# A new order for the expert loop of a cross-attention and expert-retrieval kernel

## The chip, the cores and the metric

The kernel runs on one core of a Trainium2 chip: TensorE for matmuls, VectorE, ScalarE, POOL (GpSimd) for a few helpers, and SyncE, from whose queue all DMAs go. The metric is the device time of one execution in microseconds, the median of several.

## What is computed

Eight tiles of 128 tokens. Each goes through a gated cross-attention (not touched by this change) and then through an expert layer. For one tile, with `h` the layer's hidden row (128 wide):

```python
scores, idx = lax.top_k(sim, 8)                    # 8 heads, 2 sides, 45 keys each
all_scores = sx[..., :, None] + sy[..., None, :]   # 64 pairs a head
sc, pk = lax.top_k(all_scores, 8)
indices = take_along_axis(ix * 45 + iy, pk)        # 64 experts a token, of 2048
z = einsum('btd,bthkd->bthk', h, down_embed[indices])
z = silu(z * softmax(sc))
out = einsum('bthk,bthkd->btd', z, up_embed[indices])
x = x + tanh(g_ffn) * out
```

## The kernel before, in words

No row of the embeddings is gathered by DMA. For a tile, `inner` computes the product of `h` with all 2048 experts on TensorE (`z`, f32), which is split into three bf16 parts (`part_z` on ScalarE copies a part, `take_off` on TensorE subtracts it). An expert number is cut into a low part (7 bits, 0 to 127) and a high part (4 bits, 0 to 15). The 128 partitions carry two halves ("sides") of a tile: the pair j and its partner in the other half.

* `gather` (L1113) picks z: for each of 64 pairs three matmuls 128x32, with a one-hot of the low part (`pick_r`, made by `mask_rows` from a broadcast of all low parts) as weights. Each result has 32 columns, 16 high parts for each side. `select_z` (L842) multiplies them by the one-hot of the high part, `pick_hi` (`mask_hi`), reads PSUM directly in eight pieces, sums (`z_k`), and multiplies by the probability (`act_in`). ScalarE takes the tanh of it (`tanh_act`).
* `weights` (L857) makes the weight of each pair from it, in three bf16 parts, and spreads them over the high parts as `wt_hi`, with the four quarters of `pick_k` (`mask_k`), the one-hot of the low part the other way round, in between.
* `scatter` (L1128) is the reverse of the gather: 192 matmuls of 128x32 with `pick_k` as weights and `wt_hi` moving, in four quarters; ScalarE copies each quarter to `wt_e` (`take_wt`, L547). `combine` (L1148) multiplies `wt_e` by `up_embed`, sixteen f32 matmuls of 256 columns. `finish` (L879) on VectorE adds the residual and lets SyncE store.
* `layer_up`, the SiLUs, `layer_down` and `similarities` belong to the tile two ahead; `top_keys` and `top_experts` on VectorE search its best experts (8 maxima at a time), and the end of `top_experts` computes the expert numbers from them: one-hots of the picked positions times the key numbers (`chosen`), a sum (`side_i`), the number (`expert_u`), its parts (`part_u`), and `lo_bf`, the low part in bf16. SyncE stores `lo_bf` to memory and reads it back broadcast to all partitions, 2 MB (L322).

The order on every engine is written out by hand: each engine has a function `experts(t)`, called for t = -1 and 0 in full, for 1 to 5 as a hardware loop, and for 6 and 7 in full. In `experts(t)`, tile t is weighted, scattered and combined, tile t+1 goes through inner and gather, tile t+2 through layer_up to top_experts. Engines meet at counting semaphores (`wait_ge`, `reuse`). A step waits where it stands, and everything behind it on its engine waits as well. SyncE's queue per pass: two stores of `lo_bf`, the broadcast, the store of the output.

Ahead of it stands the attention loop, for which POOL multiplies k by a head mask (L387), and VectorE finds an inverse root in small steps: `qk_var`, `qk_bits`, `root` (L668 to L676). POOL's setup ends with three iotas (L377 to L379).

## Time and profile before

| what | before |
|---|---|
| median of 3 runs | 454.16 us (450.62 to 455.48) |
| the profiled execution | 453.15 us, span 451.3 us |
| busy, share of the span | TensorE 85%, VectorE 82%, ScalarE 45%, POOL 10% |
| DMA | 27.88 MB, mean 62 GB/s |
| chain that ended last | VectorE 47%, TensorE 27%, issue 16%, ScalarE 6% |

Times in rows are microseconds unless they are marked ns. L12 is line 12 of the kernel. Names such as `area`, `bank` and `wide` are big shared buffers: `bank` and `wide` are PSUM (banks 0 to 3, and 4 to 7), `area` holds many tiles, so the line says which. PE is TensorE, PEld its weight loads, DVE VectorE, ACT ScalarE. A row of the timeline gives start, duration, instruction and, in brackets, how long its engine was idle before and what ended that. "issue" in the chain is time in which the engine waited for nothing that is shown. A group's start-to-start time is a little less than the sum of its durations, because ends overlap.

### The profile page before, as it was taken

To read this page: it belongs to the slowest core of one execution; us is meant where nothing else is said; L and a number is where in the kernel's file an instruction comes from. 1 tells how busy PE (TensorE), PEld (TensorE's weight loads), DVE (VectorE), ACT (ScalarE), POOL (GpSimd) and SP (SyncE) were. 2 spreads that over 40 slices of the span, in tenths; PEclk is the share of its full clock that TensorE was granted. 3 is DMA by queue.
4 is the path that set the end of the run, shared out by engine and by line. 5 is a ranking of instruction groups with operands and counts; after the bars stand their busy time and mean duration, and the time that the engine had idled before them with its cause. 6 is when DMAs were issued, how large, how long until landed. Compare 5 with 4: busy or idle time off the path is not lost.

```text
span 451.3 us, 12461 instructions
## 1 busy us (share of the span) xinstructions
PE 382.2 (85%) x4780; PEld 321.8 (71%) x4780; DVE 369.8 (82%) x1222; ACT 202.1 (45%) x436; POOL 47.3 (10%) x57
## 2 busy tenths in 40 slices
PE   0867899889988987519899989989989999977996
PEld 0635677657666877319789779779879889875895
DVE  4777987886885547897999999998999999999760
ACT  1224256345344634614824924815815816606321
POOL 2542143043044000000000000000000000000000
PEclk9979989998898998659998999998998989988899
DMA  7314342000000000323005005005004013022000
GB/s 227 88 26 137 110 156 67 1 17 17 1 0 1 0 2 2 129 91 159 3 2 200 3 3 199 0 1 197 0 25 174 0 48 151 0 94 106 4 14 13
DMA packets 14659, 27.88 MB, mean 62 GB/s; under 512 B 4770, under 2 KB 12964, under 8 KB 13476
## 3 DMA queue, kind: packets, MB, share of 16 engines
q1 hardware_dynamic: 14628, 27.46, 17.3%
q8 instruction: 20, 0.33, 0.3%
q14 instruction: 11, 0.09, 0.1%
HBM read 26.28 MB, written 1.18 MB: 61 GB/s over the span
## 4 chain that ended last, share of the span: by engine, by line
DVE 47%; PE 27%; issue 16%; ACT 6%; DMA 1%; DVEq 1%; POOL 1%; SPq 0%; ACTq 0%; POOLq 0%
DVE top_i L765 5%; DVE wt_hi L874 5%; PE bank L1153 4%; PE wide L1124 4%; DVE side_i L805 3%; PE bank L1062 3%; DVE top_v L761 3%; DVE qk_bits L669 2%; PE bank L971 2%; DVE pick L780 2%; DVE area L849 2%; PE wide L954 2%; DVE smax L688 2%; DVE best L776 2%; DVE pick_hi L827 2%
## 5 line engine op out<-in xcount | busy, mean ns | idle before, releaser
L1153 PE MATMUL bank<-up_sb,area 128*128 128x256 f32 x256 | 59.1, 390 | 6.7 <-ACT area L552 6.7
L1153 PEld LDWEIGHTS bank<-up_sb,area 128*128 128x128 f32 x256 | 49.2, 195 | 16.5 <-issue 6.2
L1124 PE MATMUL wide<-area 128*128 128x32 bf16 x1536 | 41.3, 179 | 18.4 <-DVE area L821 9.2
L1124 PEld LDWEIGHTS wide<-area 128*128 128x128 bf16 x1536 | 40.5, 97 | 20.6 <-DVE area L821 9.7
L523 ACT ACTIVATE area<-wide 128x512 bf16<-128x512 f32 x72 | 41.0, 598 | 7.3 <-PE wide L1101 3.7
L836 DVE TENSOR_TENSOR area<-lo_hi_k,iota_row 128x2048 bf16<-128x2048 bf16 x32 | 39.0, 1218 | 0.0
L387 POOL TENSOR_TENSOR area<-area,head_mask 128x1024 f32<-128x1024 f32 x16 | 30.0, 1897 | 79.9 <-ACT area L434 79.9
L1144 PEld LDWEIGHTS wide<-wt_hi,area 128*128 128x128 bf16 x1344 | 35.2, 96 | 3.1 <-DVE wt_hi L874 0.9
L1144 PE MATMUL wide<-wt_hi,area 128*128 128x32 bf16 x1344 | 35.6, 176 | 0.9 <-DVE wt_hi L874 0.9
L442 ACT ACTIVATE area<-area 128x1024 f32<-128x1024 f32 x16 | 16.9, 1057 | 43.1 <-DVE area L692 43.1
L954 PE MATMUL wide<-area 128*128 128x512 f32 x64 | 34.7, 673 | 1.1 <-POOL area L387 0.8
L552 ACT ACTIVATE area<-wide 128x256 f32<-128x256 f32 x56 | 29.2, 637 | 12.6 <-PE wide L1144 11.4
L971 PEld LDWEIGHTS bank<-area 128*128 128x128 f32 x256 | 30.2, 194 | 3.4 <-issue 3.2
L971 PE MATMUL bank<-area 128*128 128x34 f32 (+1 forms) x256 | 29.8, 277 | 0.0
L849 DVE TENSOR_TENSOR area<-wide,pick_hi 64x256 f32<-64x256 f32 x64 | 27.0, 422 | 3.3 <-PE wide L1124 1.8
L874 DVE TENSOR_TENSOR wt_hi<-pick_hi,wt_part 128x2048 bf16<-128x2048 bf16 (+1 forms) x33 | 28.5, 927 | 0.0
L1094 PE MATMUL wide<-hp_t,down_sb 128*128 (+1 forms) x192 | 27.0, 296 | 1.3 <-DVE area L849 1.3
L1094 PEld LDWEIGHTS wide<-hp_t,down_sb 128*128 128x128 f32 x192 | 26.2, 212 | 2.5 <-DVE area L849 1.4
L688 DVE TENSOR_REDUCE smax<-wide 128x8 f32<-128x896 f32 (+1 forms) x32 | 20.5, 683 | 4.9 <-PE wide L954 4.9
L561 ACT ACTIVATE area<-part_u 128x128 f32<-128x128 uint32 x8 | 2.5, 310 | 45.9 <-DVE part_u L811 45.9
L1062 PE MATMUL bank<-xn_t,wup_sb 128*128 (+1 forms) x144 | 22.9, 327 | 0.1
L919 PE MATMUL bank<-ident,area 128*128 128x128 f32 x72 | 13.3, 297 | 11.2 <-DVE area L711 7.1
(160 smaller groups left out, 734.4 us busy)
## 6 DMA issues: line engine op xcount, KB each, us to landing
area<-lo_scratch SPq DMA_DIRECT2D x8, 2048.0 KB, 7.2
up_sb<-up SPq DMA_DIRECT2D x1, 2048.0 KB, 9.7
x<-x SPq DMA_DIRECT2D x1, 1024.0 KB, 5.6
area<-x_t SPq DMA_DIRECT2D x8, 128.0 KB, 2.0
wup_sb<-w_up_t SPq DMA_DIRECT2D x1, 1024.0 KB, 5.0
down_sb<-down_t SPq DMA_DIRECT2D x1, 1024.0 KB, 5.0
out<-y_out SPq DMA_DIRECT2D x8, 128.0 KB, 6.7
area<-w_kv SPq DMA_DIRECT2D x1, 512.0 KB, 3.9
```

The costliest lines, as they stand in the source:

```text
L387: pool.tensor_tensor(k_diag[:, g, :, :], k_t[:, g, :].unsqueeze(1).broadcast_to([P, HG, P]), head_mask[:, :].unsqueeze(2).broadcast_to([P, ...
L523: act.activation(z_part[:, part, q, :, :].rearrange("p t c -> p (t c)"), bank[z_bank[q]], ACT.Copy).then_inc(s(("z_top_ready", "z_mid_read ...
L836: last = dve.tensor_tensor(pick_k[:, pairs, :].rearrange("p j (r i) -> p j r i", i=2), lo_hi_k[:, 0, pairs, :].unsqueeze(2).broadcast_to([ ...
L849: last = dve.tensor_tensor(z_sel[rows, q * QP:(q + 1) * QP, :], bank[gather_bank(t)[q]].rearrange("p (j s c) -> p j s c", s=2, c=EC)[rows, ...
L874: last = dve.tensor_tensor(wt_hi[:, part, pairs, :].rearrange("p j (r i) -> p j r i", i=2), pick_hi[:, pairs, :].rearrange("p j (r i) -> p ...
L954: last = mm(bank[4 + 2 * g + half], q_t[:, g, :], k_diag[:, g, half * HG // 2:(half + 1) * HG // 2, :].rearrange("p h c -> p (h c)"), star ...
L971: last = mm(bank[1 + g][:, h * 2 * (HD + 1):(h + 1) * 2 * (HD + 1)], prob_t[:, g * HG + h, :], v_ext[:, bass.ds(t, 1), g * HG + h, :, :].r ...
L1062: last = mm(bank[up_bank(t)[half]][:, c * P:(c + 1) * P], wup_sb[:, d, i * P:(i + 1) * P], xn1_t[:, d, bass.ds(t * P, P)], start=d == 0, s ...
L1094: last = mm(bank[z_bank[q]].rearrange("p (t c) -> p c t", c=4)[:, c, :], down_sb[:, 4 * q + c, :], hp_t[:, bass.ds(t * P, P)], start=c == ...
L1124: last = mm(bank[gather_bank(t)[q]][:, j * 2 * EC:(j + 1) * 2 * EC].rearrange("p (s q c) -> p s q c", q=4, c=4), pick_r[:, pair, :], z_par ...
L1144: last = mm(bank[scatter_bank(t)[q]][:, j * 2 * EC:(j + 1) * 2 * EC], pick_k[:, pair, :], wt_hi[:, part, pair, :], start=part == 0, stop=p ...
L1153: last = mm(bank[2][:, 0:D], wt_e[:, c, :], up_sb[:, c, :], start=c == 0, stop=c == EC - 1)
```

## The change

* The order of a pass. On TensorE `gather(t+1)` comes before `combine(t)`, and the last two take_offs of tile t+1 are spread differently around the scatter. On VectorE `select_z(t+1)` stands inside `top_experts(t+2)`, between the maxima and the index search, no longer at the head of the next pass; `finish(t)` moves from the end of pass t into `weights(t+1)`. The special order of the last passes goes.
* The gather is evicted by ScalarE (`take_z`, eight copies of 64x256) into `z_got`, and `select_z` is one multiply of 128x1024 in SBUF. The gather uses four banks (6, 3, 4, 7).
* `pick_hi` has 16 columns for each pair in place of 32. `wt_hi` keeps 32, with zeros in the other side's half: POOL zeroes it once ahead of the attention loop, and VectorE writes each side by itself, six writes instead of three.
* `take_wt` copies both sides in one instruction, with the columns in another order. `numbers` is one instruction.
* The index selection is laid so that the eight values of a sum stand next to each other.

TensorE, end of the loop body. Before (`wide<-wt_hi` is the scatter, `wide<-area` of L1124 the gather, `up_sb` combine, `minus_ident` take_off):

```order
L919 MATMUL bank<-ident,area 128x128 x2
L1134 ISA [waits z_sel_read,wt_hi_ready]
L1144 MATMUL wide<-wt_hi,area 128x32 [waits z_low_ready]
L1144 MATMUL wide<-wt_hi,area 128x32 x95
...
L1151 REGISTER_ALU [waits y_ready,wt_e_ready]
L1153 MATMUL bank<-up_sb,area 128x256 [waits by_k_ready]
L1153 MATMUL bank<-up_sb,area 128x256 x15
L1124 MATMUL wide<-area 128x32 [waits wt_e_ready,z_low_ready,pick_r_ready]
L1124 MATMUL wide<-area 128x32 x143
L1124 MATMUL wide<-area 128x32 [waits z_sel_read]
L1124 MATMUL wide<-area 128x32 x47
```

The same place now:

```order
L926 MATMUL bank<-ident,area 128x128 x2
L1108 MATMUL bank<-area,minus_ident 128x512 [waits z_top_ready]
L1108 MATMUL wide<-area,minus_ident 128x512 [waits z_top_ready]
L1144 ISA [waits z_got_ready,pick_k_ready,wt_hi_ready]
L1152 MATMUL wide<-wt_hi,area 128x32 [waits z_low_ready]
L1152 MATMUL wide<-wt_hi,area 128x32 x95
...
L1133 MATMUL wide<-area 128x32 [waits wt_e_ready]
L1133 MATMUL wide<-area 128x32 x47
L1133 MATMUL bank<-area 128x32 x48
...
L1161 MATMUL bank<-up_sb,area 128x256 [waits by_k_ready,y_ready,wt_e_ready]
L1161 MATMUL bank<-up_sb,area 128x256 x15
```

The gather stands right behind the scatter, its last quarter waits for an eviction of the scatter and no longer for VectorE, and combine has it between itself and the scatter.

VectorE, in `top_experts` of the loop body, now (`best` is the maxima, `pick` their positions):

```order
L783 TENSOR_TENSOR bshift<-best 128x64 [waits dve_step]
L852 TENSOR_TENSOR area<-area,pick_hi 128x1024 [waits z_got_ready,pick_hi_ready]
L853 TENSOR_REDUCE z_k<-area 128x64 [waits dve_step]
L854 TENSOR_TENSOR act_in<-z_k,prob_k 128x64 [waits dve_step]
L786 MAX_INDEX pick<-best,area 128x8 x8
L789 TENSOR_SCALAR pick<-pick 128x64 [waits dve_step]
```

The first of the three instructions of select_z waits for ScalarE's copy of the whole gather, and half of the search for tile t+2 is behind it.

POOL, at the end of the setup, now:

```order
L374 TENSOR_TENSOR x<-x,bo_t 128x2048 [waits bo_ready]
L377 IOTA iota_p 128x1
L378 IOTA iota_row 128x128
L402 MEMSET wt_hi 128x6144
L386 TENSOR_TENSOR area<-area,head_mask 128x1024 [waits k_t_ready]
```

The zero fill stands between the iotas and the first product for the attention loop; the iota of 1024 columns is gone.

The diff, cut to its core:

```diff
--- before.py
+++ after.py
...
-        pick_hi = sb("pick_hi", [P, PAIRS, 2 * EC], bf16)
+        pick_hi = sb("pick_hi", [P, PAIRS, EC], bf16)
...
-        gather_bank = lambda t: (5, 6, 7, 4) if at(t, B - 1) else (5, 6, 7, 5)
-        scatter_bank = lambda t: (0, 1, 3, 0) if at(t, B - 2) else (5, 6, 7, 5)
+        gather_bank = (6, 3, 4, 7)
+        scatter_bank = (5, 6, 7, 5)
...
-            pool.iota(iota8[:, :, :], pattern=[[1, K], [0, 2 * HK]], base=0, channel_multiplier=0, allow_small_or_imprecise_dtypes=True)
...
+            pool.memset(wt_hi[:, :, :, :], 0.0).then_inc(s("wt_hi_zero"), 1)
...
+            def take_z(t, q):
+
+                act.wait_ge(s("z_got_ps"), 4 * t + q + 1)
+                if q == 0:
+                    reuse(act, "act_in_ready", t)
+                for side in range(2):
+                    rows = slice(side * PAIRS, (side + 1) * PAIRS)
+                    last = act.activation(z_got[rows, q * QP:(q + 1) * QP, :],
+                                          bank[gather_bank[q]].rearrange("p (j s c) -> p j s c", s=2, c=EC)[rows, :, side, :], ACT.Copy)
+                last.then_inc(s("z_got_ready"), 1)
+
             def take_wt(t, q):
                 if q == 0:
                     reuse(act, "out_ps", t)
                 act.wait_ge(s("wt_e_ps"), 4 * t + q + 1)
-                for side in range(2):
-                    act.activation(
-                        wt_e[:, :, side * PAIRS + q * QP:side * PAIRS + (q + 1) * QP].rearrange("p c j -> p j c"),
-                        bank[scatter_bank(t)[q]].rearrange("p (j s c) -> p j s c", s=2, c=EC)[:, :, side, :],
-                        ACT.Copy).then_inc(s("wt_e_ready"), 1)
+                act.activation(wt_e.rearrange("p c (s j) -> p c s j", s=2)[:, :, :, q * QP:(q + 1) * QP],
+                               bank[scatter_bank[q]].rearrange("p (j s c) -> p c s j", s=2, c=EC), ACT.Copy).then_inc(s("wt_e_ready"), 1)
 
             def numbers(t):
 
                 act.wait_ge(s("part_ready"), t + 1)
                 reuse(act, "by_k_ps", t)
-                act.activation(by_token[:, 0, :, :], part_u[:, 0:1, :].broadcast_to([P, 2, HK]), ACT.Copy)
-                act.activation(by_token[:, 1, 0, :], part_u[:, 1, :], ACT.Copy)
-                act.activation(by_token[:, 1, 1, :], part_u[:, 1, :], ACT.Copy, bias=float(EC)).then_inc(s("numbers_ready"), 1)
+                act.activation(by_token[:, 0:2, :, :], part_u[:, :, :].unsqueeze(2).broadcast_to([P, 2, 2, HK]), ACT.Copy).then_inc(s("numbers_ready"), 1)
...
                 if at(t, -1):
                     exp_best(0)
-                    numbers(0)
-                if there(t + 1):
+                if there(t + 1):
+                    numbers(t + 1)
                     for part, q in ((1, 0), (1, 1), (0, 2), (2, 0), (2, 1), (0, 3)):
                         part_z(t + 1, part, q)
                     take_by_k(t + 1)
-                if at(t, B - 2):
-                    for part, q in ((1, 2), (1, 3), (2, 2), (2, 3)):
-                        part_z(B - 1, part, q)
+                    part_z(t + 1, 1, 2)
+                    part_z(t + 1, 1, 3)
                 if there(t):
                     take_wt(t, 0)
                     take_wt(t, 1)
-                if there(t + 1) and not at(t, B - 2):
-                    part_z(t + 1, 1, 2)
-                    part_z(t + 1, 1, 3)
+                if there(t + 1):
+                    part_z(t + 1, 2, 2)
+                    part_z(t + 1, 2, 3)
                 if there(t):
                     take_wt(t, 2)
                     take_wt(t, 3)
-                if there(t + 1) and not at(t, B - 2):
-                    part_z(t + 1, 2, 2)
-                    part_z(t + 1, 2, 3)
-                if there(t + 2):
+                if at(t, -1):
+                    exp_best(1)
+                if there(t + 1):
+                    for q in range(4):
+                        take_z(t + 1, q)
+                if there(t + 2) and not at(t, -1):
                     exp_best(t + 2)
-                    numbers(t + 2)
+                if there(t + 1):
+                    tanh_act(t + 1)
...
-            def top_experts(t):
+            def top_experts(t, meanwhile=lambda: None):
...
+                meanwhile()
...
-                link(dve.tensor_tensor(chosen[:, :, :].rearrange("p a (k g) -> p a k g", k=K), one_hot[:, :, :].rearrange("p a (k g) -> p a k g", k=K),
-                                       top_f[:, :, :].unsqueeze(2).broadcast_to([P, K, K, 2 * NH]), ALU.mult))
+                link(dve.tensor_tensor(chosen[:, :, :].rearrange("p (g k) a -> p g k a", k=K), one_hot[:, :, :].rearrange("p (g k) a -> p g k a", k=K),
+                                       top_f[:, :, :].unsqueeze(2).broadcast_to([P, 2 * NH, K, K]), ALU.mult))
                 sum_exps()
-                link(dve.tensor_reduce(side_i[:, :, :, :].rearrange("p k s h -> p (k s h)"), chosen[:, :, :].rearrange("p a x -> p x a"), X, ALU.add))
+                link(dve.tensor_reduce(side_i[:, :, :].rearrange("p s x -> p (s x)"), chosen[:, :, :], X, ALU.add))
...
-                dve.tensor_tensor(pick_hi[:, :, :].rearrange("p j (r i) -> p j r i", i=2), lo_hi_k[:, 1, :, :].unsqueeze(2).broadcast_to([P, PAIRS, EC, 2]),
-                                  iota_row[:, 0:2 * EC].rearrange("p (r i) -> p r i", i=2).unsqueeze(1).broadcast_to([P, PAIRS, EC, 2]),
+                dve.tensor_tensor(pick_hi[:, :, :].rearrange("p j (r i) -> p j r i", i=2), lo_hi_k[:, 1, :, :].unsqueeze(2).broadcast_to([P, PAIRS, EC // 2, 2]),
+                                  iota_row[:, 0:EC].rearrange("p (r i) -> p r i", i=2).unsqueeze(1).broadcast_to([P, PAIRS, EC // 2, 2]),
...
-                for q in range(4):
-                    dve.wait_ge(s("z_sel_ps"), 4 * t + q + 1)
-                    for side in range(2):
-                        rows = slice(side * PAIRS, (side + 1) * PAIRS)
-                        last = dve.tensor_tensor(z_sel[rows, q * QP:(q + 1) * QP, :],
-                                                 bank[gather_bank(t)[q]].rearrange("p (j s c) -> p j s c", s=2, c=EC)[rows, :, side, :],
-                                                 pick_hi[rows, q * QP:(q + 1) * QP, side * EC:(side + 1) * EC], ALU.mult)
-                    last.then_inc(s("z_sel_read"), 1)
-                dve.wait_ge(s("z_sel_read"), 4 * (t + 1))
-                link(dve.tensor_reduce(z_k[:, :], z_sel[:, :, :], X, ALU.add))
+                dve.wait_ge(s("z_got_ready"), 4 * (t + 1))
+                link(dve.tensor_tensor(z_got[:, :, :], z_got[:, :, :], pick_hi[:, :, :], ALU.mult))
+                link(dve.tensor_reduce(z_k[:, :], z_got[:, :, :], X, ALU.add))
                 dve.tensor_tensor(act_in[:, :], z_k[:, :], prob_k[:, :], ALU.mult).then_inc(s("act_in_ready"), 1)
...
+                if there(t - 1) and not at(t, B - 1):
+                    finish(t - 1)
...
-                if at(t, B - 2):
-                    mask_rows(B - 1)
-                pieces = 4 if at(t, B - 1) else 1
+                if at(t, 0):
+                    dve.wait_ge(s("wt_hi_zero"), 1)
+                pieces = 2 if at(t, B - 1) else 1
                 for i in range(pieces):
                     pairs = slice(i * PAIRS // pieces, (i + 1) * PAIRS // pieces)
                     for part in range(3):
-                        last = dve.tensor_tensor(wt_hi[:, part, pairs, :].rearrange("p j (r i) -> p j r i", i=2),
-                                                 pick_hi[:, pairs, :].rearrange("p j (r i) -> p j r i", i=2),
-                                                 wt_part[:, part, pairs, :].unsqueeze(2).broadcast_to([P, PAIRS // pieces, EC, 2]), ALU.mult)
+                        for side in range(2):
+                            rows = slice(side * PAIRS, (side + 1) * PAIRS)
+                            last = dve.tensor_tensor(wt_hi[rows, part, pairs, side * EC:(side + 1) * EC].rearrange("p j (r i) -> p j r i", i=2),
+                                                     pick_hi[rows, pairs, :].rearrange("p j (r i) -> p j r i", i=2),
+                                                     wt_part[rows, part, pairs, :].unsqueeze(2).broadcast_to([PAIRS, PAIRS // pieces, EC // 2, 2]), ALU.mult)
...
                 if there(t):
-                    select_z(t)
-                    weights(t, lambda i: mask_k(t, i))
+                    weights(t, lambda i: None if at(t, B - 1) else mask_k(t, i))
                 if there(t + 1) and not at(t, -1):
-                    if not at(t, B - 2):
-                        mask_rows(t + 1)
+                    mask_rows(t + 1)
                     mask_hi(t + 1)
                 if there(t + 2):
                     top_keys(t + 2)
-                    top_experts(t + 2)
+                    top_experts(t + 2, lambda: first_masks() if at(t, -1) else select_z(t + 1))
                 if at(t, -1):
-                    mask_rows(0)
-                    mask_hi(0)
+                    select_z(0)
+                if at(t, B - 2):
+                    for quarter in range(4):
+                        mask_k(B - 1, quarter)
+                    select_z(B - 1)
                 if at(t, B - 1):
-                    finish(t - 1)
-                if there(t) and not at(t, B - 2):
-                    finish(t)
+                    finish(B - 2)
+                    finish(B - 1)
+
+            def first_masks():
+                mask_rows(0)
+                mask_hi(0)
...
-                reuse(pe, "z_low_ready", 4 * (t - 1))
+                reuse(pe, "z_got_ready", 4 * t - 5)
...
-                reuse(pe, "wt_e_ready", 8 * (t - 1) if at(t, B - 1) else 8 * t)
+                reuse(pe, "wt_e_ready", 4 * t - 2)
                 for q in range(4):
-                    if q == 3 and not at(t, B - 1):
-                        pe.wait_ge(s("z_sel_read"), 4 * t + 1)
+                    if q == 3:
+                        reuse(pe, "wt_e_ready", 4 * t - 1)
...
                 if q == 0:
                     pe.wait_ge(s("wt_hi_ready"), t + 1)
-                    pe.wait_ge(s("z_sel_read"), 4 * (t + 1))
+                    pe.wait_ge(s("pick_k_ready"), t + 1)
+                    pe.wait_ge(s("z_got_ready"), 4 * (t + 1))
                     if there(t + 1):
                         pe.wait_ge(s("z_low_ready"), 4 * t + 6)
-                    if at(t, B - 2):
-                        pe.wait_ge(s("top_ready"), B)
-                if at(t, B - 1):
-                    pe.wait_ge(s("wt_hi_ready"), t + 1 + q)
+                if q == 2 and at(t, B - 1):
+                    pe.wait_ge(s("wt_hi_ready"), t + 2)
                 if q == 3:
-                    pe.wait_ge(s("wt_e_ready"), 8 * t + 2)
+                    pe.wait_ge(s("wt_e_ready"), 4 * t + 1)
...
-                if at(t, B - 2):
-                    for part, q in ((0, 2), (0, 3), (1, 2), (1, 3)):
-                        take_off(B - 1, part, q)
-                    gather(B - 1)
+                    take_off(t + 1, 0, 2)
+                    take_off(t + 1, 0, 3)
                 if there(t):
                     scatter(t, 0)
                     scatter(t, 1)
-                if there(t + 1) and not at(t, B - 2):
-                    take_off(t + 1, 0, 2)
-                    take_off(t + 1, 0, 3)
+                if there(t + 1):
+                    take_off(t + 1, 1, 2)
+                    take_off(t + 1, 1, 3)
                 if there(t):
                     scatter(t, 2)
                     scatter(t, 3)
-                if there(t + 1) and not at(t, B - 2):
-                    take_off(t + 1, 1, 2)
-                    take_off(t + 1, 1, 3)
+                if there(t + 1):
+                    gather(t + 1)
                 if there(t):
                     combine(t)
-                if there(t + 1) and not at(t, B - 2):
-                    gather(t + 1)
```

## Rows read from the trace of the kernel before

**Rows 1.** Table by stages: length, busy time of each engine, granted clock, DMA share, GB/s.
```profile
313.40:346.30 32.90, 30.55 (x511) 27.93 (x510) 31.27 (x115) 17.22 (x41) 0.00 (x0) 0.95 0.18 68
```
**Rows 2.** Chain of waits: start us, us, what; wt_hi of tiles 1 and 5.
```profile
247.93 3.49 DVE wt_hi L874 x3
...
379.05 3.49 DVE wt_hi L874 x3
```
**Rows 3.** VectorE's timeline, one pass: start, us, engine, line, op, out<-in, count [idle before].
```profile
327.59 0.08 DVE L780 MATCH_VALUE_LOAD pick<-best,area 128x8 f32 x1
...
334.33 0.19 DVE L815 CAST lo_bf<-part_u 128x64 bf16<-128x64 uint32 x1
...
335.10 3.53 DVE L849 TENSOR_TENSOR area<-wide,pick_hi 64x256 f32<-64x256 f32 x8
...
341.91 0.23 DVE L861 SCALAR_TENSOR_TENSOR wt<-act_tanh,act_in 128x64 f32<-128x64 f32 x1 [0.63 <-ACT act_tanh L545]
...
349.72 2.35 DVE L821 TENSOR_SCALAR area<-area,iota_p 128x8192 bf16<-128x8192 bf16 x1
```
**Rows 4.** TensorE's timeline of the same pass.
```profile
317.07 2.56 PE L1144 MATMUL wide<-wt_hi,area 128*128 128x32 bf16 x96
...
323.65 7.17 PE L1153 MATMUL bank<-up_sb,area 128*128 128x256 f32 x32 [0.75 <-ACT area L552]
...
336.01 1.37 PE L1124 MATMUL wide<-area 128*128 128x32 bf16 x48 [1.59 <-DVE area L849]
337.40 3.15 PE L1062 MATMUL bank<-xn_t,wup_sb 128*128 x16
```
**Rows 5.** TensorE's timeline of an earlier pass, without a fall of the clock.
```profile
271.89 2.05 PE L1062 MATMUL bank<-xn_t,wup_sb 128*128 x16
...
283.00 0.49 PE L919 MATMUL bank<-ident,area 128*128 128x128 f32 x3
```
**Rows 6.** Groups by line and form: count | busy us, mean ns of one | idle before.
```profile
L552 ACT ACTIVATE area<-wide 128x256 f32<-128x256 f32 x24 | 12.5, 639 | 0.8 <-PE wide L1144 0.4
...
L805 DVE TENSOR_REDUCE side_i<-chosen 128x128 f32<-128x1024 bf16 x3 | 5.8, 1940 | 0.0
...
L854 DVE TENSOR_REDUCE z_k<-area 128x64 f32<-128x1024 f32 x3 | 3.7, 1220 | 0.1
L827 DVE TENSOR_TENSOR pick_hi<-lo_hi_k,iota_row 128x2048 bf16<-128x2048 bf16 x3 | 3.7, 1218 | 0.0
L539 ACT ACTIVATE lo_hi_k<-bank 64x256 bf16<-64x256 f32 x6 | 2.2, 372 | 0.1
L786 DVE TENSOR_TENSOR area<-iota,pick2f 128x1024 bf16<-128x1024 bf16 x3 | 2.1, 693 | 0.1
```
**Rows 7.** SyncE's timeline, and the view of line 322, the broadcast.
```profile
337.13 0.35 SPq L322 DMA_DIRECT2D area<-lo_scratch  x1
...
DMA to landing us min/median/max: 7.0/7.2/8.4
```
**Rows 8.** Timelines of VectorE (tile 0's lo_bf) and of TensorE (the last combine).
```profile
184.57 0.19 DVE L815 CAST lo_bf<-part_u 128x64 bf16<-128x64 uint32 x1
...
441.52 7.17 PE L1153 MATMUL bank<-up_sb,area 128*128 128x256 f32 x32 [1.12 <-ACT area L552]
```
**Rows 9.** POOL and VectorE at the start (timeline), and POOL's groups by form.
```profile
23.16 1.01 POOL L378 IOTA iota<- 128x1024 bf16 x1
23.19 1.02 DVE L669 TENSOR_SCALAR qk_bits<-qk_var 128x32 int32<-128x32 int32 x1
...
24.25 0.18 DVE L670 TENSOR_SCALAR root<-qk_bits 128x32 int32<-128x32 int32 x1
...
L343 POOL MEMSET area<- 128x128 f32 x1 | 0.2, 206 | 0.3 <-POOLq L1244 0.3
...
L345 POOL MEMSET minus_half<- 128x8 f32 x1 | 0.1, 103 | 0.0
```

51 lines of the change are left out of this document (25 added, 26 removed).

## The prediction

> **What bounds the kernel now.** I read the table by stages first. From about 180 us on the kernel is the expert loop, eight tiles, and in one pass of it VectorE is busy 31.27 of 32.9 us and TensorE 30.55, ScalarE 17.22 [rows 1]. So two engines are nearly full, and the question is which has slack. The chain of waits answers it: from wt_hi of tile 1 (247.93) to wt_hi of tile 5 (379.05) four passes take 131.12 us, 32.8 each [rows 2], and nearly all of the chain between them is VectorE. VectorE's own timeline of one pass [rows 3] has a single hole, 0.63 us before `wt`, where it waits for the tanh. TensorE's timeline of the same pass [rows 4] has two holes: 0.75 us before combine (for ScalarE's eviction) and 1.59 us before the last quarter of the gather, which needs a bank that VectorE's `select_z` has yet to read. Behind the second hole the granted clock falls and the first sixteen matmuls of layer_up take 3.15 us; in a pass without that fall the same sixteen take 2.05 [rows 5]. So TensorE's lost time is given to it by VectorE: the loop is bound by VectorE's serial work, with TensorE's own work close under it.
>
> **VectorE's work in one pass.** Eight PSUM multiplies at 3.53 us [rows 3] become one SBUF multiply of 128x1024 f32. Its nearest row is the reduce of the same shape, 1.22 us [rows 6], taken as 1.25 with the link: -2.3 (bounds -1.4 if it costs as much again as 2.1, which nothing shows, and -2.9 at the 0.69 of the bf16 form). `mask_hi` halves from 2048 to 1024 columns: 1.22 to 0.69 [rows 6], -0.55. The reduce that makes `side_i` reads eight elements 256 bytes apart and takes 1.94; now they are adjacent, and a contiguous reduce over as many elements is 1.22 [rows 6]: -0.7 (bounds 0 and -1.2). One `probabilities` instead of two: -0.13. `pick2f` is twice as wide: +0.1. The tanh is asked for a whole top-k earlier, so its 0.63 [rows 3] goes. `wt_hi` stays what it was: three writes of 2048 columns become six of 1024 on half the partitions, and a form of 1024 costs 0.69, about 0.61 when started back to back: 3.65 against 3.4, +0.25. `finish`, the masks and the top-k searches keep their prices. 32.8 - 3.95 = 28.85 us of work.
>
> **The wait that takes the old one's place.** `select_z` of tile t+1 now stands inside the top-k of tile t+2 and needs all of gather(t+1). From the end of wt_hi(t), VectorE gets there after 32.8 - 22.1 (from `pick` at 327.59 to the next `mask_rows` at 349.72 [rows 3]) - 0.55 = 10.1 us. TensorE needs, from the same moment, 0.1 to start, 5.3 for scatter with two take-offs (96 matmuls are 2.56, 2.4 start to start) and 4.9 for a gather, which has as many matmuls of the same form as the whole scatter, 192 [rows 4]. ScalarE's last quarter adds two evictions of 64x256 at 0.37 [rows 6], 0.7 with the handovers (1.3 if they cost the 0.64 of a strided one). That is 11.0: VectorE waits 0.9 us. **One pass is 29.7 us**, 3.1 less.
>
> Does TensorE keep up? At full clock: scatter with its four take-offs 5.8, gather 4.9, combine 7.0 (7.17 less pipelining) [rows 4], and from layer_up to the turn of the token rows 283.00 - 271.89 = 11.1 plus 0.3 [rows 5]; together 29.1, and some 0.4 for take-offs that wait for ScalarE. 29.5 is under 29.7 by very little. layer_down(t+3) now also waits for `finish(t)`, which has moved behind VectorE's top-k and first two masks: 11.0 + 2.65 + 6.2 + 2.8 = 22.6 after wt_hi(t), and TensorE arrives at 10.3 + 7.0 + 5.3 = 22.6. No wait, and no slack either.
>
> The broadcast of the low index bits is needed earlier too. `lo_bf` is written at 334.33 and the broadcast issued at 337.13 lands 7.2 later, 10.0 in all [rows 3, 7]; the mask that reads it used to come 15.4 later and now comes 15.4 - 5.0 (select_z) - 0.6 (the wait) + 0.25 = 10.05 later. If it is late by 0.5, the 0.9 of wait before select_z covers it. SyncE's store of the previous tile stands behind the broadcast in its queue, as now.
>
> ScalarE: eight evictions of the gather more (+2.3 started back to back), four of the scatter instead of eight, two instructions less in `numbers`. A scatter eviction wrote 4 bytes every 512 and took 0.64 for 256 elements; a contiguous one of 512 takes 0.60 [rows 6], so I take 0.6 for the new form (four times: -2.0 a pass). It now reads PSUM 128 bytes apart. By the Trainium skill, SBUF — State Buffer, Door 1: The DMA port swizzle, PSUM has 8-byte lines and strides across them slow matmuls; if that held for ScalarE's reads, each would be about 1.1 by the old form's excess, and the sum would be 0.5 higher, at the last combine only, since ScalarE has over 10 us idle in a pass.
>
> **The way in.** `lo_bf` of tile 0 comes 0.8 earlier (side_i, probabilities), at 183.7 for 184.57 [rows 8], and its mask no longer stands behind the whole top-k of tile 1; it starts when the broadcast lands, 10.0 later, at 193.7, and gather(0) at 196.0. `select_z(0)` ends at 205.0 (after the rest of top-k 1, which fills the gather's time), and ScalarE's SiLUs of tile 2 queue behind the tanh that waits for it: a table load and eight SiLUs, 3.7, put layer_down(2) at 208.8. Scatter(0) follows 6.6 later at 215.4, select_z(1) 11 later at 226.3, and wt_hi(1) ends 29.7 - 11.0 = 18.7 later, at 245.0. Before: 247.93 + 3.49 = 251.4. **-6.4.**
>
> **The four passes** to wt_hi(5): 4 x 3.1 = **-12.3**, at 363.8.
>
> **The way out.** One pass more (29.7), scatter(6) 5.4, gather(7) 4.9, combine(6) 7.0, scatter(7) 4.8 (its weights come in two pieces, ready as combine ends), 0.8 for the last eviction, and from the last combine to the end 451.3 - 441.52 = 9.8 [rows 8]: 62.4, against 451.3 - 382.5 = 68.8. **-6.4.**
>
> **What the start pays.** POOL drops a 1.01 us iota and gets a zero fill of wt_hi, 6144 columns, ahead of the attention loop. A fill of 8 columns takes 0.103, one of 128 takes 0.206 [rows 9], 0.86 ns a column: 5.3 us, from 23.4 to 28.6. POOL itself is idle until 29.1 there. But VectorE's `qk_bits` at 23.19 lasts 1.02 us, to the very end of the iota that started at 23.16, where `root`, as small, takes 0.18 [rows 9]: a one-input VectorE instruction stands still while POOL holds an instruction that only writes. So `root`, at 24.25 before, starts at about 28.5. Everything up to 180 us hangs on this chain one tile behind another: **+4.2** (bounds 0 if a fill does not block, and 4.8). 
>
> **Sum:** -6.4 - 12.3 - 6.4 + 4.2 = -20.9, a span of 430.4. The profiled execution took 453.15 with a span of 451.3, so 432.2; the median of the runs shown, 454.16, is 1.0 above that execution, so **433 us**, 0.953 of before. Runs of this kernel spread over 450.62 to 455.48, so within 1% counts as no change.
>
> **Rivals.**
> 1. TensorE becomes the bound. Its order has three places without slack, and wherever it idles the f32 matmuls behind may fall to half clock. With the fall of today once a pass (1.1 for the first sixteen, about 0.6 for the rest) a pass is 31.2: six passes of 1.5 more, 442. For: 3.15 against 2.05 [rows 4, 5] and the tight margins. Against: the cause, the 1.59 hole, is removed, and the 0.75 one with it. 22%.
> 2. The zero fill is cheap: written by words, 3072 x 0.86 ns = 2.6, it would delay `root` by 1.7, and if it does not block at all, by 0. 430.5 or 429. 15%.
> 3. The end on the other side, from ScalarE: the evictions of the scatter, now strided in PSUM, stand ahead of those of the gather in ScalarE's queue. Two of them and two part_z, then two more, end 4.6 + 4d after wt_hi for a duration d, and select_z waits beyond d = 1.6. To lose the 21 us, 3 us a pass are needed, d = 2.4, four times the contiguous 0.60 [rows 6]; at d = 2.6 it is 458. Against: the worst stride in the trace costs 0.64 for 256 elements. 4%. With d near 2.0, 446: 5%.
> 4. The order moves, but what leaves VectorE comes back as waits at the new places (z_got, the broadcast, `finish`) and a pass is 32.3: 451. 4%.
>
> My forecast, 428 to 438, has 50%. The range: below to rival 2 with a cheap multiply, 425; above past rival 1, 444. **Chances:** faster by over 1% (under 449.6) 0.92, within 1% 0.04, slower 0.04.
>
> **What would show it.** Right: wt_hi to wt_hi 29.7; one wait of about 0.9 before the multiply of select_z; no 1.59 hole in TensorE, layer_up's first sixteen at 2.0; `side_i` 1.2; `root` of tile 0 starting at 28.5 behind a 5.3 fill. Wrong: a multiply over 2, TensorE at half clock in layer_up, evictions of the scatter over 1.6, or layer_down waiting for `y_out`.

## The result and the profile after

The changed kernel takes **440.77 us** at the median (440.54 to 441.93, four runs) against 454.51 (450.62 to 455.48) on the same chip: a ratio of **0.9718, 95% interval 0.9659 to 0.9778**. The forecast was 433 us, in a range of 425 to 444. The direction is right and the time lies in the range, but outside the 428 to 438 that had half of the chances: of the 21 us that the sum promised 13.7 came. The profiled run has a span of 440.2 us against 451.3. Executions that took over 1.5% more than the fastest of the same kernel are in a slower state and are left out of all medians, ranges and ratios here.

Page of the kernel after: busy time by engine, then the 40 slices of TensorE, VectorE and the granted clock.

```profile
PE 374.6 (85%) x4765; PEld 314.2 (71%) x4780; DVE 351.5 (80%) x1179; ACT 212.8 (48%) x452; POOL 51.4 (12%) x57
...
PE   0839898989988997846799999899999999993996
...
DVE  3798789779778335688987988989989989988770
...
PEclk9976989998998898886899999999999999998889
```

From the 23rd slice to the 36th the clock stands at 9, TensorE at 9 (once at 8) and VectorE at 8 or 9: the loop is full. The weak places of the clock lie in front of the loop (8, 6, 8 in slices 18 to 20) and behind it. The table by stages has the steady loop, two passes (length, busy PE, PEld, DVE, ACT, POOL, granted clock, DMA share, GB/s); [rows 1] is the row of before.

```profile
284.00:314.40 30.40, 29.25 (x509) 26.62 (x511) 28.15 (x110) 18.79 (x44) 0.00 (x0) 1.00 0.19 74
314.40:344.90 30.50, 29.27 (x509) 26.64 (x511) 28.25 (x110) 18.89 (x45) 0.00 (x0) 1.00 0.20 74
```

VectorE's work in a pass fell from 31.27 to 28.2 us, 3.1 less, but the pass only by about 2.4. VectorE's timeline of one pass and a bit, of after; [rows 3] are its like of before (start, length, engine, line, op, out<-in, count, [idle before <-what ended it]).

```profile
303.68 0.20 DVE L821 CAST lo_bf<-part_u 128x64 bf16<-128x64 uint32 x1
304.20 1.23 DVE L842 TENSOR_TENSOR area<-lo_hi_k,iota_row 128x2048 bf16<-128x2048 bf16 x1 [0.32 <-issue]
305.34 0.22 DVE L860 SCALAR_TENSOR_TENSOR wt<-act_tanh,act_in 128x64 f32<-128x64 f32 x1
...
310.13 4.18 DVE L877 TENSOR_TENSOR wt_hi<-pick_hi,wt_part 64x1024 bf16<-64x1024 bf16 x6
314.34 2.35 DVE L827 TENSOR_SCALAR area<-area,iota_p 128x8192 bf16<-128x8192 bf16 x1
316.61 0.68 DVE L833 TENSOR_TENSOR pick_hi<-lo_hi_k,iota_row 128x1024 bf16<-128x1024 bf16 x1
...
325.57 1.22 DVE L852 TENSOR_TENSOR area<-area,pick_hi 128x1024 f32<-128x1024 f32 x1 [1.11 <-ACT area L554]
```

The pass is a loop of two legs. **Leg one**, from the end of wt_hi (314.3) to select_z's multiply (325.57), 11.2 us, goes over TensorE and ScalarE: the multiply waits 1.11 us for the last eviction of the gather. **Leg two**, from there to the next end of wt_hi, 19.2 us, is VectorE alone; the tanh wait of before is gone. TensorE's timeline of the same stretch, for [rows 4]:

```profile
314.44 2.56 PE L1152 MATMUL wide<-wt_hi,area 128*128 128x32 bf16 x96 [0.25 <-DVE wt_hi L877]
...
324.51 7.15 PE L1161 MATMUL bank<-up_sb,area 128*128 128x256 f32 x32
331.50 1.95 PE L1069 MATMUL bank<-xn_t,wup_sb 128*128 x16
...
337.70 2.02 PE L1080 MATMUL bank<-h_t,wdown_sb 128*128 128x128 f32 x16 [0.68 <-DVE y_out L885]
```

The holes of 0.75 and 1.59 us are gone and layer_up's first sixteen are at 1.95. Two new, small holes are there: 0.68 before layer_down, for finish, and 0.25 before the scatter.

**What a pass is, in all runs below:** the starts of wt_hi of tile 2 and of tile 5, a third of the distance. Before: 280.07 (the first row) and 379.05 [rows 2], 33.0 (the forecast's 32.8 was taken over four passes). After, from the other two rows, 30.47:

```profile
280.07 3.49 DVE L874 TENSOR_TENSOR wt_hi<-pick_hi,wt_part 128x2048 bf16<-128x2048 bf16 x3
...
279.67 4.18 DVE L877 TENSOR_TENSOR wt_hi<-pick_hi,wt_part 64x1024 bf16<-64x1024 bf16 x6
...
371.07 4.18 DVE L877 TENSOR_TENSOR wt_hi<-pick_hi,wt_part 64x1024 bf16<-64x1024 bf16 x6
```

### The profile page after: what moved, and what is told of

The parts are those of the page before. It is cut to its first block, busy times and chain, and to the rows that moved or that the text cites. A ratio compares the mean times of both kernels' runs of the same rounds, so it can differ in the third digit from the quotient of the medians.

```text
span 440.2 us, 12418 instructions
## 1 busy us (share of the span) xinstructions
PE 374.6 (85%) x4765; PEld 314.2 (71%) x4780; DVE 351.5 (80%) x1179; ACT 212.8 (48%) x452; POOL 51.4 (12%) x57
## 4 chain that ended last, share of the span: by engine, by line
DVE 39%; PE 35%; issue 14%; ACT 6%; DMA 3%; POOL 1%; DVEq 1%; SPq 1%; ACTq 0%; POOLq 0%
PE wide L1152 9%; PE wide L1133 6%; DVE wt_hi L877 6%; PE wide L961 4%; PE bank L978 3%; DVE qk_bits L674 3%; DVE pick L786 2%; DVE area L842 2%; DVE z_k L853 2%; DVE area L852 2%; DVE side_i L812 2%; PE bank L1133 2%; PE bank L1080 2%; PE bank L1161 2%; PE bank L926 2%
## 5 line engine op out<-in xcount | busy, mean ns | idle before, releaser
L1152 PEld LDWEIGHTS wide<-wt_hi,area 128*128 128x128 bf16 x1536 | 40.5, 97 | 13.0 <-DVE wt_hi L877 8.0
L1152 PE MATMUL wide<-wt_hi,area 128*128 128x32 bf16 x1536 | 41.4, 178 | 8.4 <-DVE wt_hi L877 8.4
L523 ACT ACTIVATE area<-wide 128x512 bf16<-128x512 f32 x72 | 41.1, 600 | 9.0 <-PE wide L1101 6.9
L961 PE MATMUL wide<-area 128*128 128x512 f32 x64 | 37.9, 727 | 0.8 <-POOL area L386 0.5
L1133 PE MATMUL wide<-area 128*128 128x32 bf16 x1152 | 31.7, 177 | 5.7 <-DVE area L827 5.5
L1133 PEld LDWEIGHTS wide<-area 128*128 128x128 bf16 x1152 | 30.3, 96 | 6.1 <-DVE area L827 5.8
L877 DVE TENSOR_TENSOR wt_hi<-pick_hi,wt_part 64x1024 bf16<-64x1024 bf16 (+1 forms) x54 | 33.8, 626 | 0.7
L978 PE MATMUL bank<-area 128*128 128x34 f32 (+1 forms) x256 | 29.5, 276 | 0.0
L562 ACT ACTIVATE area<-wide 128x512 f32<-128x512 f32 x32 | 19.1, 597 | 20.8 <-PE wide L1152 19.9
L554 ACT ACTIVATE area<-wide 64x256 f32<-64x256 f32 x48 | 18.1, 378 | 17.9 <-PE wide L1133 17.7
L926 PEld LDWEIGHTS bank<-ident,area 128*128 128x128 f32 x72 | 9.6, 156 | 23.7 <-DVE area L716 12.7
L926 PE MATMUL bank<-ident,area 128*128 128x128 f32 x72 | 13.7, 305 | 15.0 <-DVE area L685 7.1
L961 PEld LDWEIGHTS wide<-area 128*128 128x128 f32 x64 | 13.5, 231 | 15.2 <-issue 13.8
```

What stands on the lines that cost most here:

```text
L523: act.activation(z_part[:, part, q, :, :].rearrange("p t c -> p (t c)"), bank[z_bank[q]], ACT.Copy).then_inc(s(("z_top_ready", "z_mid_read ...
L877: last = dve.tensor_tensor(wt_hi[rows, part, pairs, side * EC:(side + 1) * EC].rearrange("p j (r i) -> p j r i", i=2), pick_hi[rows, pairs ...
L926: return pe.transpose(to, what, ident[:, :])
L961: last = mm(bank[4 + 2 * g + half], q_t[:, g, :], k_diag[:, g, half * HG // 2:(half + 1) * HG // 2, :].rearrange("p h c -> p (h c)"), star ...
L978: last = mm(bank[1 + g][:, h * 2 * (HD + 1):(h + 1) * 2 * (HD + 1)], prob_t[:, g * HG + h, :], v_ext[:, bass.ds(t, 1), g * HG + h, :, :].r ...
L1133: last = mm(bank[gather_bank[q]][:, j * 2 * EC:(j + 1) * 2 * EC].rearrange("p (s q c) -> p s q c", q=4, c=4), pick_r[:, pair, :], z_part[: ...
```

## The experiments

The first theory after the result was: the change is a bundle with gains (order, eviction, index layout) and with losses of its own (the zero fill at the start, six writes of wt_hi instead of three), and the rest of what was missed is TensorE's clock ahead of the loop and behind it. The rival was that the two engines bind together, so that no single part shows its price. Each run takes one part.

| kernel | median us | ratio to before (95%) | pass us | first mask_rows at |
|---|---|---|---|---|
| after, again | 440.57 | 0.975 (0.970 to 0.981) | 30.47 | 197.8 |
| fill early | 436.01 | 0.963 (0.959 to 0.968) | 30.47 | 192.6 |
| before + fill alone | 459.5 | 1.014 (1.009 to 1.019) | 32.8 | 205.0 |
| old layout (fill early) | 445.5 | 0.986 (0.979 to 0.993) | 31.22 | 197.1 |
| VectorE evicts (fill early) | 442.94 | 0.979 (0.970 to 0.987) | 31.67 | 193.9 |
| old order, first try | 496.41 | 1.096 (1.090 to 1.103) | 39.5 | 196.7 |
| old order, second | 455.49 | 1.005 (1.000 to 1.009) | 31.60 | 201.3 |
| wide one-hots | 433.25 | 0.956 (0.951 to 0.961) | 30.07 | 194.3 |
| finish early (fill early) | 440.63 | 0.970 (0.964 to 0.976) | 31.23 | 196.1 |
| mask_k early, finish stays (fill early) | 433.5 | 0.958 (0.952 to 0.964) | 30.19 | 193.6 |
| mask_k and finish early (fill early) | 433.85 | 0.963 (0.957 to 0.969) | 29.94 | 195.1 |
| best (fill early) | 431.55 | 0.953 (0.948 to 0.958) | 29.68 | 193.2 |

The last column is a warning. Six of the kernels with the fill early run the same instructions up to the top-k of tile 0, and their profiles reach the first mask_rows anywhere from 192.6 to 196.1 us; the changed kernel, run twice, reaches it at 199.2 and 197.8, and the two runs of the old order at 196.7 and 201.3. Whatever a single span says to less than some 4 us may come from there. The first pass goes its own way too: from wt_hi of tile 0 to that of tile 1 it is 32.60 us with the fill early, 31.15 with finish early as well and 31.34 in the old order. From tile 2 to tile 5 the pass of one kernel repeats to a few hundredths (and it is 30.47 in both runs of the changed kernel and with the fill early). So prices are read from the pass, and totals only beside it. (The runs were made in three groups on three chips, each with its own runs of the kernel before, at 453.9, 453.0 and 454.3 us.)

### The zero fill

**again** is the changed kernel as it stands.

> The changed kernel once more, as the base for the runs beside it. Both theories: 440.8 us at the median, ratio to the kernel before 0.972, six passes of 30.5 us between scatter starts, and the VectorE's first step of the square root (L674) lasting 5.4 us beside the zero fill.

It gave 440.57 us and a pass of 30.47, as expected. One detail was not: qk_bits (L674) took its usual 0.24 us, and the next step, root, stood still in its place:

```profile
23.87 5.16 DVE L675 TENSOR_SCALAR root<-qk_bits 128x32 int32<-128x32 int32 x1
```

So the fill holds up whichever of the two steps it meets. **fill_early** moves one line of GpSimd up:

```diff
                                base=MAIN - 1, pattern=[[-1, P]], channel_multiplier=P).then_inc(s("side_rows_ready"), 1)
+            pool.memset(wt_hi[:, :, :, :], 0.0).then_inc(s("wt_hi_zero"), 1)
...
-            pool.memset(wt_hi[:, :, :, :], 0.0).then_inc(s("wt_hi_zero"), 1)
             steps(pool, attention, 2, chain, behind=1)
```

> The changed kernel with GpSimd's zero fill of wt_hi moved up to where GpSimd idles (from 4.2 us on, 7.7 us of idle before its first power), and nothing else. Theory (the fill itself delays VectorE by its own length, and all that follows moves with it): the L674 step falls from 5.4 to 0.2 us, root starts near 24.3, the loop's passes stay at 30.5, and the end moves up by 4.4 us, less up to 0.7 where the one-input multiply at 8.7 us now waits for the fill's end at 9.5: 436.4 to 437.1 us. Rival (later waits, a DMA or TensorE at half clock, take up the shift): the early part moves by 4 us but the end by under 2: 439 to 441.

Timelines of GpSimd and VectorE at the start of the changed kernel:

```profile
23.38 5.22 POOL L402 MEMSET wt_hi<- 128x6144 bf16 x1
...
23.23 5.41 DVE L674 TENSOR_SCALAR qk_bits<-qk_var 128x32 int32<-128x32 int32 x1
28.67 0.18 DVE L675 TENSOR_SCALAR root<-qk_bits 128x32 int32<-128x32 int32 x1
```

and with the fill early:

```profile
4.16 5.21 POOL L367 MEMSET wt_hi<- 128x6144 bf16 x1
...
7.61 0.74 DVE L625 TENSOR_REDUCE means<-bqk 128x16 f32<-128x256 f32 x2
8.38 1.05 DVE L627 TENSOR_SCALAR means<-means 128x96 f32<-128x96 f32 x1
...
23.76 0.24 DVE L674 TENSOR_SCALAR qk_bits<-qk_var 128x32 int32<-128x32 int32 x1
24.03 0.18 DVE L675 TENSOR_SCALAR root<-qk_bits 128x32 int32<-128x32 int32 x1
```

The median fell by 4.6 us, 0.4 beyond the expectation; root starts 4.6 earlier than in the first profile of the change. The fill still blocks the one small instruction that meets it: L627 lasts 1.05 us until the fill's end at 9.4 where it took 0.21, and the reduces ahead of it, which run beside the fill, take what they took. By the Trainium skill, SBUF — State Buffer, Who interferes with whom, VectorE and GpSimd share one pair of ports as an exclusive lock for a whole instruction, which a tensor_scalar can want and a reduce never does; these rows agree, 5.41 against 0.24 us, and 0.74 for the two reduces beside the fill against 0.73 without one. **fill_alone** puts the same line into the kernel before (with a wait for it ahead of the first write of wt_hi):

> The kernel before with the zero fill of wt_hi alone, at the place where the change has it, behind GpSimd's last iota. Theory (VectorE's one-input step waits for the fill's end and everything after is later by that): one step of the square root lasts until 28.7 to 29.7 us (the kernel before still has the 1.01 us iota table ahead of the fill), the first mask_rows moves from 198.6 to about 203, and the end is 4.3 to 5.3 us later: 458.5 to 459.5 us, ratio 1.010 to 1.012. Rival (later waits take the shift up): under 2 us, 454 to 456.

It gave 459.5 us, at the upper end of what was expected. The kernel before, whose runs spread from 450.1 to 455.5, has 453.0 beside it: +6.5, and by the interval of the ratio 4.0 to 8.8. In the profile root's instruction lasts 5.32 us (qk_bits ahead of it 1.02, beside the iota), so the step behind it starts 5.0 later than before; the first mask_rows comes at 205.0, where 203 was expected and the kernel before has 198.6. In both kernels, then, the fill delays the start by about its own length and nothing later takes it up. The size is read from fill_early, whose runs agree better: that term of the forecast stands.

### The order

**old_order** puts combine ahead of the gather again, select_z at the head of VectorE's step and finish at its end:

```diff
# TensorE
-                if there(t + 1):
-                    gather(t + 1)
                 if there(t):
                     combine(t)
+                if there(t + 1):
+                    gather(t + 1)
# VectorE
                 if there(t):
+                    select_z(t)
...
-                    top_experts(t + 2, lambda: first_masks() if at(t, -1) else select_z(t + 1))
+                    top_experts(t + 2, lambda: first_masks() if at(t, -1) else None)
```

> The changed kernel with the old order of the loop alone: combine ahead of the next gather on TensorE, select_z at the head of the VectorE's step, finish at its end; the 16-column one-hots, ScalarE's eviction of the gather, the new index layout and the fill stay. Theory (the order puts combine's 7.15 us under the selection's work): from the end of wt_hi to select_z the path is scatter 5.1, combine 7.15, gather 5.3 and the last take_z 0.8 = 18.4, and VectorE's own work there is 17.9; then select_z 2.7, the wait for tanh 0.3, masks and weights 10.3: a pass of 31.7 to 32.0 against 30.5. Six passes and the ends: about +9, 449 to 451 us. The order is then worth about 1.3 of the 2.3 us a pass that the change gave. Rival (VectorE's work alone sets the pass, the order gives nothing): 30.2 to 30.6 a pass, 440 to 442 us.

Neither theory gave 39.5 us a pass. VectorE's timeline shows why:

```profile
317.78 0.22 DVE L798 TENSOR_REDUCE bsum<-bexp 128x8 f32<-128x64 f32 x1 [8.37 <-ACT bexp L529]
```

ScalarE's queue still had take_z ahead of exp_best, so the exponentials stood behind evictions of a gather that now came after combine. An order is a matter of all queues; the edit had moved two of three. **old_order2** moves ScalarE's too (exp_best ahead of take_z, tanh where it was before the change).

> The old order of the loop again, now with ScalarE's queue in it too: exp_best ahead of the evictions take_z and tanh at its old place, so that bexp no longer waits behind the gather (8.37 us of VectorE's idle time at L798 in the first try, whose pass was 38 us). Theory (the order is worth the part of combine that the selection's work can't cover): scatter 5.1, combine 7.15 (with 0.7 of wait for the last take_wt), gather 5.3 and take_z 0.8 after wt_hi, then select_z 2.7, tanh 0.3, masks and weights 10.3: 31.7 to 32.6 a pass, 449 to 454 us. Rival (VectorE's own work of 29.3 sets the pass, the order gives nothing): 30.5 a pass, 440 to 442.

The pass is 31.60, just under the expectation, so **the order is worth 1.1 us a pass** in the steady loop. VectorE waits 2.3 to 2.9 us before select_z where the new order waits 1.11:

```profile
323.46 7.17 PE L1157 MATMUL bank<-up_sb,area 128*128 128x256 f32 x32 [0.69 <-ACT area L562]
330.48 1.36 PE L1129 MATMUL wide<-area 128*128 128x32 bf16 x48
...
336.28 1.22 DVE L853 TENSOR_TENSOR area<-area,pick_hi 128x1024 f32<-128x1024 f32 x1 [2.32 <-ACT area L554]
```

The median missed, 455.5 where 449 to 454 was expected. The profile is 15.0 us longer than that of the changed kernel's second run, and the trace says where. The first mask_rows comes 3.5 later, in the stretch that differs from run to run. The six passes from wt_hi of tile 0 to that of tile 6 add 4.0 and not six times 1.1, as the first of them is 1.3 shorter and the second only 0.6 longer. The rest is the last tile: from the mask of tile 7 (411.57) to its wt_hi (435.58) it is 24.0 us, where the changed kernel (the run again) needs 16.2 (404.17 to 420.39). With the last gather behind a whole combine the selection of the last tile has nothing else to cover it, and combine's 7.15 falls on the path once. The kernel before had avoided that with a written exception for its last tile, which this experiment does not have: from wt_hi of tile 6 to that of tile 7 it takes 18.0 us, this run 28.2. So the last tile's exception was the old order's own remedy, and the order itself is priced by the pass.

### The index layout and the eviction

**old_layout** lays top_f, pick2f, one_hot, chosen and side_i out as before (on top of the early fill):

```diff
-                link(dve.tensor_reduce(side_i[:, :, :].rearrange("p s x -> p (s x)"), chosen[:, :, :], X, ALU.add))
+                link(dve.tensor_reduce(side_i[:, :, :, :].rearrange("p k s h -> p (k s h)"), chosen[:, :, :].rearrange("p a x -> p x a"), X, ALU.add))
```

> The changed kernel with the index selection laid out as before (eight-way one-hots innermost by position, reduction over strided columns), its iota table and the zero fill both made early where GpSimd idles; so it compares with the kernel that only has the fill early. Theory (VectorE's stretch from select_z to the next mask_rows lies on the path in full): the reduction takes 1.94 against 1.21 us, the cast of the picks 0.19 to 0.21 against 0.29, so +0.6 to +0.7 a pass: a pass of 31.1, and +5 us in all (it acts 8 times): 441 to 443. Rival (TensorE sets the pass, VectorE's work has slack): passes stay at 30.5, 436 to 438 us.

```profile
299.95 1.92 DVE L812 TENSOR_REDUCE side_i<-chosen 128x128 f32<-128x1024 bf16 x1
```

+0.75 a pass, the 0.71 of this row against 1.21 and a few hundredths beside it: what lies on leg two counts in full. The median, +9.5 against fill_early, is more than the +5 expected; the profile, 7.5 longer, has 4.4 of it before the first mask_rows already. The layout, acting there once, can explain 0.75 of that, and the edit itself 1.0: its iota of 1.01 us stands ahead of the early fill, so L629, the instruction that meets the fill, ends 1.0 later (it lasts 1.98 us for 1.05), and root starts at 25.02 for 24.03. The rest is the stretch that differs from run to run. **evict_dve** lets VectorE multiply straight from the gather's banks and takes ScalarE's take_z out (on top of the early fill):

```diff
-                dve.wait_ge(s("z_got_ready"), 4 * (t + 1))
-                link(dve.tensor_tensor(z_got[:, :, :], z_got[:, :, :], pick_hi[:, :, :], ALU.mult))
+                for q in range(4):
+                    dve.wait_ge(s("z_got_ps"), 4 * t + q + 1)
+                    for side in range(2):
+                        rows = slice(side * PAIRS, (side + 1) * PAIRS)
+                        last = dve.tensor_tensor(z_got[rows, q * QP:(q + 1) * QP, :],
+                                                 bank[gather_bank[q]].rearrange("p (j s c) -> p j s c", s=2, c=EC)[rows, :, side, :],
+                                                 pick_hi[rows, q * QP:(q + 1) * QP, :], ALU.mult)
+                    last.then_inc(s("z_got_ready"), 1)
```

> The kernel with the early fill, where VectorE multiplies straight out of the gather's banks (eight instructions of 64x256, 0.44 us each, as before the change) and ScalarE evicts nothing; 16-column one-hots and order stay. Theory (the eviction by ScalarE turned 3.53 us of VectorE's work into 1.22 and a wait of 1.1, so the gain from it is 1.2 a pass, not 2.3): a pass of 31.6 to 31.8, 443.5 to 446 us beside 436. Rival (the full 2.3 us count): 32.7 a pass, 452 us.

31.67 a pass, +1.20: as the theory had it. The eviction by ScalarE takes 2.3 us of work from VectorE and gives back 1.11 of waiting, and the pass keeps the difference. The time, 442.9 (443.5 to 446 was expected), is 6.9 above fill_early's.

### Six writes or three

**wide_hots** keeps the 16-column one-hots for select_z, makes 32-column ones beside them, and spreads the weights through these in three writes over all 128 partitions; there is no zero fill then.

```diff
-                        for side in range(2):
-                            rows = slice(side * PAIRS, (side + 1) * PAIRS)
-                            last = dve.tensor_tensor(wt_hi[rows, part, pairs, side * EC:(side + 1) * EC].rearrange("p j (r i) -> p j r i", i=2),
-                                                     pick_hi[rows, pairs, :].rearrange("p j (r i) -> p j r i", i=2),
-                                                     wt_part[rows, part, pairs, :].unsqueeze(2).broadcast_to([PAIRS, PAIRS // pieces, EC // 2, 2]), ALU.mult)
+                        last = dve.tensor_tensor(wt_hi[:, part, pairs, :].rearrange("p j (r i) -> p j r i", i=2),
+                                                 pick_wide[:, pairs, :].rearrange("p j (r i) -> p j r i", i=2),
+                                                 wt_part[:, part, pairs, :].unsqueeze(2).broadcast_to([P, PAIRS // pieces, EC, 2]), ALU.mult)
```

> The changed kernel with the weights spread through 32-column one-hots by three writes of 128x2048, as in the kernel before, so without the zero fill; the 16-column one-hots are made beside them and serve the multiply of select_z alone. Theory (the 16-column form pays only in the multiply; its six 64-partition writes cost 4.18 against 3.65 us on the path, and its fill 4.5 us at the start, while the second comparison of 1.2 us falls into the 1.1 us for which VectorE waits ahead of select_z anyway): start -4.5, each of seven passes -0.4, the last pass's writes -1.0: 431 to 433.5 us, a pass of 30.0 to 30.1. Rival (VectorE's sum of work sets the pass, so the extra comparison counts in full): a pass of 31.2 and 439 to 441 us.

```profile
304.21 3.49 DVE L880 TENSOR_TENSOR wt_hi<-pick_wide,wt_part 128x2048 bf16<-128x2048 bf16 x3
307.94 2.35 DVE L831 TENSOR_SCALAR area<-area,iota_p 128x8192 bf16<-128x8192 bf16 x1 [0.24 <-DMA area<-lo_scratch]
310.21 0.68 DVE L837 TENSOR_TENSOR pick_hi<-lo_hi_k,iota_row 128x1024 bf16<-128x1024 bf16 x1
310.81 1.22 DVE L840 TENSOR_TENSOR pick_wide<-lo_hi_k,iota_side 128x2048 bf16<-128x2048 bf16 x1
...
319.23 1.23 DVE L859 TENSOR_TENSOR area<-area,pick_hi 128x1024 f32<-128x1024 f32 x1
...
413.93 3.70 DVE L880 TENSOR_TENSOR wt_hi<-pick_wide,wt_part 128x1024 bf16<-128x1024 bf16 x6
```

433.25 us and 30.07 a pass, both as expected. A second comparison of 1.22 us costs nothing, since the wait of 1.11 before select_z has vanished in its favour; and the 0.69 saved on the writes is on the path, less the 0.24 to 0.41 by which VectorE now gets to mask_rows before the broadcast has landed. So in this kernel **half of the 16-column idea is a loss**: it is right for the multiply, and for wt_hi it costs 0.4 a pass and the whole fill. The last row is that of the last tile, whose six writes have 1024 columns on all 128 partitions: they start every 0.60 us, where six of the same length on 64 partitions start every 0.70.

### Filling the wait, and the hole before layer_down

If leg one is 11.2 us whatever VectorE does, work moved from leg two into it is free up to 1.1 us. **mask_early** does that with the first mask_k, and moves finish ahead of it:

```diff
             def weights(t, meanwhile):
+                if there(t - 1) and not at(t, B - 1):
+                    finish(t - 1)
                 meanwhile(0)
...
-                    top_experts(t + 2, lambda: first_masks() if at(t, -1) else select_z(t + 1))
+                    top_experts(t + 2, lambda: first_masks() if at(t, -1) else next_z(t + 1))
+            def next_z(t):
+                mask_k(t, 0)
+                select_z(t)
```

> The changed kernel with the fill early, finish(t-1) ahead of the first mask_k, and mask_k(t+1, 0) moved from behind the wait for tanh to ahead of select_z(t+1), where VectorE waits 1.1 us for ScalarE's last eviction of the gather. Theory (the pass is a loop of two legs: wt_hi's end to select_z over TensorE, 11.2, and select_z to wt_hi's end on VectorE, 19.2): the second leg falls by 1.22, the first stays, and TensorE's own 29.5 us of work is next to bind: a pass of 29.5 against 30.5, and against the kernel with the early fill alone -5 to -6 us: 430 to 431. Rival (the 1.1 us is not slack, since TensorE's 0.7 us hole ahead of layer_down comes from VectorE's finish and stays): a pass of 30.2 or more, 434.5 to 436 us.

The pass is 29.94: better than the rival's 30.2, short of the 29.5. VectorE now waits for the broadcast in every pass of the loop, from 0.24 to 0.70 us:

```profile
306.60 2.35 DVE L827 TENSOR_SCALAR area<-area,iota_p 128x8192 bf16<-128x8192 bf16 x1 [0.24 <-DMA area<-lo_scratch]
```

Its first mask_rows came at 195.1, 2.5 later than that of fill_early, and its runs go from 432.2 to 437.5, so its median says little; between the first mask_rows and the wt_hi of tile 6 its profile is 5.6 us shorter than that of fill_early (196.4 against 202.0, from 195.12 to 391.52 and from 192.63 to 394.62). Two more runs take the pair apart. **finish_early** has the fill early and finish moved, not the mask:

> The kernel with the early fill, and finish(t-1) moved ahead of the first mask_k of weights(t), nothing else. Theory (wt_hi ends last ahead of each scatter, and TensorE's 0.7 us hole ahead of layer_down is only an earlier share of the same wait): the hole at layer_down goes, the wait ahead of scatter grows from 0.25 to about 0.95 us, the pass stays at 30.4 to 30.5, no change beside the kernel with the early fill (within 1 us). Rival (the hole ahead of layer_down is on the path): 29.8 a pass and 4 us less.

Both theories missed: the pass is not the same and not shorter but **0.76 longer**, 31.23, and the median 4.6 us above fill_early's (of the 5.2 between the two profiles 3.5 lie ahead of the first mask_rows, so the pass is the better witness). TensorE's timeline, and the table by stretches of 2 us over the same time:

```profile
248.62 2.56 PE L1152 MATMUL wide<-wt_hi,area 128*128 128x32 bf16 x96 [0.96 <-DVE wt_hi L877]
...
309.44 0.39 PE L1108 MATMUL wide<-area,minus_ident 128*128 128x512 bf16 x1
311.18 2.61 PE L1152 MATMUL wide<-wt_hi,area 128*128 128x32 bf16 x96 [1.35 <-DVE wt_hi L877]
314.01 0.63 PE L1108 MATMUL wide<-area,minus_ident 128*128 128x512 bf16 x1 [0.22 <-issue]
314.44 2.73 PE L1152 MATMUL wide<-wt_hi,area 128*128 128x32 bf16 x96
```

```profile
310.00:312.00 2.00, 0.82 (x33) 0.82 (x34) 1.95 (x3) 1.36 (x4) 0.00 (x0) 1.00 0.04 13
312.00:314.00 2.00, 1.79 (x70) 1.74 (x68) 2.00 (x3) 0.77 (x2) 0.00 (x0) 0.77 0.00 0
314.00:316.00 2.00, 1.99 (x58) 1.71 (x58) 1.85 (x18) 1.44 (x4) 0.00 (x0) 0.50 0.00 0
316.00:318.00 2.00, 2.00 (x86) 2.00 (x83) 2.00 (x23) 1.16 (x2) 0.00 (x0) 0.87 0.00 0
```

The hole ahead of layer_down did join the one before the scatter, as the theory says: 1.35 us in one piece from the scatter of tile 2 on. But about 2 us after the matmuls resume the granted clock drops to 0.50, 1.2 instead of 2.4 GHz, for about 3.4 us. The take-off of 512 columns takes 0.63 instead of 0.38 us, the gather ends later, and VectorE's wait before select_z is 1.69 instead of 1.11: +0.6 on leg one. The rest, 0.2, is VectorE's wait at the head of the loop's code, 0.51 before finish where it was 0.32 before mask_k (both "issue"). With the two holes apart, 0.68 and 0.25, the clock stays at 1.00 in all passes from wt_hi of tile 1 on.

The first row shows that the joining alone did not do it. At the scatter of tile 1 the joined hole has the 0.95 us that the theory gave it, and the clock stays at 1.00. Behind it the gather stops once for 0.51 us ("issue", at 257), the next hole is 1.36, and from there on each hole of 1.35 is followed by a fall, which lengthens the pass and with it the next hole. That reads like a state that keeps itself up, but no run was made to show it.

Is it then the length of the hole? Two other runs speak against it. These are layer_down's sixteen matmuls and the hole ahead of them in old_layout (first row) and in two passes of evict_dve:

```profile
337.48 2.02 PE L1081 MATMUL bank<-h_t,wdown_sb 128*128 128x128 f32 x16 [1.43 <-DVE y_out L886]
...
337.60 2.02 PE L1084 MATMUL bank<-h_t,wdown_sb 128*128 128x128 f32 x16 [1.89 <-DVE y_out L889]
...
369.26 2.94 PE L1084 MATMUL bank<-h_t,wdown_sb 128*128 128x128 f32 x16 [1.89 <-DVE y_out L889]
```

In old_layout a hole of 1.43 or 1.44, longer than finish_early's, leaves the clock at 1.00 in every pass. In evict_dve one of 1.89 leaves it at 1.00 at 337.60, and the same hole one pass later is followed by a fall (0.54 from 370 to 372). So the fall in finish_early comes with every scatter from tile 2 to tile 5, and it costs the 0.6; what decides whether a hole is followed by a fall is not shown. **mask_no_finish** is the other half:

> The kernel with the early fill and mask_k(t+1, 0) ahead of select_z(t+1), but finish(t-1) left where the change has it. Theory (once VectorE's leg is shorter, TensorE's own work of 29.5 and the hole ahead of layer_down set the pass together): layer_down waits 0.2 to 0.7 us for y_out, the pass is 29.9 to 30.2, half way between 30.5 and the 29.9 of the kernel with both moves, 1 to 3 us less than with the early fill alone. Rival (the hole costs nothing here either): a pass of 29.9, the same as with both moves.

30.19 a pass, at the upper end of what was expected, with layer_down's hole at 0.29 to 0.53. That looks like a price of 0.25 for the hole, but the rows give another place:

```profile
307.98 2.35 DVE L827 TENSOR_SCALAR area<-area,iota_p 128x8192 bf16<-128x8192 bf16 x1 [1.09 <-DMA area<-lo_scratch]
```

From mask_rows to the next lo_bf VectorE takes 19.73 to 19.75 us in the steady passes of both mask_early and this kernel. The rest of the pass, from lo_bf to the mask_rows that waits for its broadcast, is 10.19 on the mean there and 10.44 here. So in both kernels the pass is VectorE's work and the landing of the broadcast, and the 0.25 is how late it landed; the broadcast is issued 2.8 us after lo_bf in both, and what makes the landing differ is not shown. No run shows that layer_down's hole costs anything.

**best** adds one swap to mask_early, mask_hi ahead of mask_rows:

```diff
-                    mask_rows(t + 1)
                     mask_hi(t + 1)
+                    mask_rows(t + 1)
```

> The kernel with the early fill, finish(t-1) and mask_k(t+1, 0) both moved up, and mask_hi(t+1) ahead of mask_rows(t+1), so that VectorE compares the experts' high parts while the broadcast of their low parts still lands (0.24 us of wait in three of the passes of the kernel without this). Theory: a pass of 29.5 to 29.8 where that kernel has 29.9, TensorE without a hole over 0.5 us, and 0 to 2 us less in all: 430 to 435 us. Rival (mask_rows 0.7 us later delays the gather): 30.2 or more a pass.

**431.55 us, 0.953 of before (0.948 to 0.958)**, against 440.57 for the change as it stands; 29.68 a pass. TensorE's busy share of it:

```profile
302.00:331.70 29.70, 29.02 (x512) 26.55 (x513) 28.22 (x111) 18.86 (x44) 0.00 (x0) 1.00 0.22 83
```

with 0.3 to 0.4 us of wait before each scatter: both engines are nearly full, and a next gain would probably have to take work from TensorE. The 0.26 between 29.94 and 29.68 fits the wait that the swap fills: mask_rows no longer waits for the broadcast (0.24 to 0.70 us a pass in mask_early), and mask_hi, now ahead of it, waits 0.19 to 0.29 for its input. That the rest of the 2.3 us between the two medians is its doing is not shown, as the stretch ahead of the loop differs by 1.9 between their profiles.

## Why the forecast was right, and where its sum was off

The sign, the mechanism (VectorE's serial work, a new order and one new wait) and most of the places were right, the size was not: a span of 430.4 was forecast and 440.2 came, 9.8 more. That the time lies in the range at all is in part luck: the range reached beyond 438 to take in rival 1, whose mechanism did not come. By its own steps:

- **The start, +4.2.** Right: +4.4 at root (24.25 [rows 9] to 28.67), by a fill of 5.22 us forecast at 5.3. In this profile it was qk_bits that stood still, and in the second run root. Rival 2, the cheap fill, is refuted. By the Trainium skill, VectorE: DVE Perf Modes, Zero memsets can be issued as uint32, a zero fill of bf16 may go at 4 bytes per element on VectorE; no run here tries that on GpSimd.
- **VectorE's work.** Leg two was to be 18.7 and is 19.2. The multiply took 1.22 for 1.25, the side_i reduce 1.21 for 1.22, mask_hi 0.68. **The term that was mis-sized is wt_hi**: "about 0.61 when started back to back: 3.65", and the six writes took 4.18, 0.70 from start to start. The 0.61 was borrowed from a form on 128 partitions and assumed for 64; on 128 partitions six such writes do start every 0.60 (wide_hots, last tile). This is 0.53 of the 0.76 us by which the pass missed 29.7.
- **Leg one, 11.0.** 11.2 with a wait of 1.11 for 0.9; the steps (scatter, gather, last eviction) are as forecast to 0.1 or 0.2; the rest of the 0.76.
- **"No wait, and no slack either"**, of layer_down. This step failed: it waited 0.68 us for `y_out`, which the prediction had put down as a sign of being wrong. Finish starts 22.8 us after wt_hi (314.3 to 337.1), forecast 22.6; the sum left out its own 0.48 us and the handover. But TensorE has the slack that the forecast denied it, since it waits for wt_hi afterwards anyway: in finish_early the hole only moved there. It gained nothing, and the kernel became slower by a fall of the clock.
- **Rival 1, TensorE at half clock in the loop: 442 us.** Its number is the nearest of all, and its mechanism did not happen in the changed kernel: the clock is 1.00 in all four passes. That its number fits is a coincidence. The mechanism exists, though: in finish_early the clock fell in each of the passes from tile 2 on, for most of the 0.76.
- **Rival 3.** The scatter's evictions, strided in PSUM, take 0.60 for 512 elements (the mean of L562 is 597 ns), as many as the contiguous ones of L523 (600). By the Trainium skill, SBUF — State Buffer, Door 1, strides across PSUM's 8-byte lines slow matmuls; ScalarE's reads show nothing of the kind here. That the old form took 639 ns for 256 [rows 6] points to its scattered writes, which the new form does not have; no run changed them alone.
- **Rival 4**, waits that eat up the gain: one came, the 1.11 before select_z, and it took back half of what the eviction saved. The pass is 30.5, not 32.3.
- **The broadcast** is in time: mask_rows follows wt_hi without a wait. But there is hardly anything to spare: 0.7 us less on VectorE and it is late by 0.24 to 0.41 (wide_hots).
- **The way in, -6.4.** With the start's +4.2, wt_hi(1) was to end at 249.2 and ended at 253.1. **This step failed in its clock**: it put the scatter 6.6 us behind the start of layer_down(2), and it came 8.5 behind (214.67 to 223.14). layer_down(2) took 3.38 us for the 2.02 of the loop, behind a hole of 2.40 us in which TensorE waited for the SiLUs. TensorE's timeline, and the row of the stretch from 214 to 218, with a granted clock of 0.64:

```profile
214.67 3.38 PE L1080 MATMUL bank<-h_t,wdown_sb 128*128 128x128 f32 x16 [2.40 <-ACT h_t L507]
...
214.00:218.00 4.00, 3.33 (x16) 3.26 (x18) 3.94 (x7) 1.59 (x5) 0.00 (x0) 0.64 1.01 426
```

  That is 1.9 of the 3.9; 1.3 were there before the loop began (mask_rows of tile 0 at 199.22 for 197.9, in the stretch whose length differs from run to run). The other 0.7 is spread over the steps from there to wt_hi(1), none of them over 0.4.
- **Four passes, -12.3.** -9.0: three times the 0.76 and a first pass of 30.7, 3.3 in all.
- **The way out, 62.4.** 64.9. Ahead of scatter(6) TensorE had been idle for 6.18 us, waiting for wt_hi(6), and the granted clock is 0.50 from 403 to 409; the take-off in it took 0.63 us for 0.38. It is 0.50 again from 427 to 430, in the last scatter, which took 5.36. The sum had that scatter's weights ready in time; TensorE waited 0.97 us for them, as the last wt_hi, in twelve writes, took 5.20.

```profile
405.45 2.74 PE L1152 MATMUL wide<-wt_hi,area 128*128 128x32 bf16 x96 [6.18 <-DVE wt_hi L877]
...
407.00:409.00 2.00, 1.78 (x51) 1.45 (x49) 2.00 (x2) 1.37 (x3) 0.00 (x0) 0.50 0.00 0
427.00:430.00 3.00, 2.70 (x96) 2.59 (x96) 0.41 (x1) 1.40 (x3) 0.00 (x0) 0.50 0.13 44
```

So the misses are 3.9 on the way in (the start's 0.2 in it), 3.3 in the passes (two thirds of it wt_hi) and 2.5 on the way out. Undone one at a time, the order gives 1.1, the layout 0.75 and the eviction 1.2 a pass, and the six writes take 0.4: 2.65, against a fall of 2.3 to 2.5. In this kernel the parts nearly add up, which fits two legs that follow one another. Halving `mask_hi` and making `probabilities` once were not undone alone.

## What to carry to other kernels

Draw the loop as legs that wait for one another and price an edit by the leg it is on: work taken from a leg that ends in a wait gives nothing, and work moved into that wait is free, up to the point where the next wait binds (here the broadcast: of 1.2 us moved, the pass kept 0.5). Read what a second and a third queue have ahead of the moved step, ScalarE's as much as TensorE's. And in a bundle test each part alone: here the kernel without the fill and without the split of three writes into six (wide_hots) is 7.3 us faster than the whole bundle.

## What the runs showed of the chip

- A memset of 6144 bf16 columns on GpSimd takes 5.22 us and holds up a VectorE tensor_scalar of 32 columns until it ends (5.41 us for 0.24, in the run again 5.16 for 0.18); the f32 reduces beside it keep their time (0.74 us for two, 0.73 without a fill).
- VectorE's bf16 one-hots take as long on 64 partitions as on 128: the product of 64x1024 lasts 0.69 us, the comparison of 128x1024 0.68. Six products of 64x1024 need 4.18 us, six of 128x1024 3.70 and three of 128x2048 3.49.
- TensorE's granted clock can fall to 0.50 behind a short hole: in finish_early it did so for about 3.4 us in each of the passes from tile 2 on, some 2 us after a hole of 1.35 us ahead of the scatter, and the pass lost 0.76 us, 0.6 of it by the clock. Holes of 0.25, 0.68 and 0.96 us left it at 1.00. But so did one of 1.43 ahead of layer_down (old_layout), and one of 1.89 there was followed by a fall in one pass and not in another (evict_dve). The length of the hole alone does not decide it.
